# Weights and Toeplitz blocks as stationary operand, x moving in 512 columns, the farthest lag in fp32

**Profile.** How to read it: one execution, slowest core, us unless ns; L and a number is a source line. 1 busy time by engine, 2 the same in 40 slices (tenths; PEclk the granted TensorE clock), 3 DMA queues, 4 the chain that set the end, 5 groups by cost and what they waited for, 6 DMA issues and landing times.

```text
span 222.4 us, 4327 instructions
## 1 busy us (share of the span) xinstructions
PE 214.8 (97%) x1408; PEld 202.4 (91%) x1408; DVE 130.9 (59%) x304; ACT 101.9 (46%) x205; POOL 90.9 (41%) x125
## 2 busy tenths in 40 slices
PE   7799999899999999999999999999999999999995
PEld 2697999799999998999899999999999999999994
DVE  2578755665565566664525656556656666566663
ACT  4534223223438323324223236356777767767760
POOL 5357899900000789400000003324455465554640
PEclk9999999999999999999999999999999999999999
DMA  6989940000000000000005302102567677767743
GB/s 183 297 302 427 420 184 1 3 0 0 0 3 1 0 0 0 0 0 0 0 8 158 132 0 50 47 31 111 174 232 225 223 236 219 233 216 224 239 148 141
DMA packets 12975, 27.07 MB, mean 122 GB/s; under 512 B 2594, under 2 KB 3138, under 8 KB 12066
## 3 DMA queue, kind: packets, MB, share of 16 engines
q1 hardware_dynamic: 12962, 26.91, 35.9%
HBM read 18.43 MB, written 8.47 MB: 121 GB/s over the span
## 4 chain that ended last, share of the span: by engine, by line
PE 88%; DVE 4%; issue 3%; DMA 2%; ACT 1%; SPq 1%; DVEq 0%; ACTq 0%
PE y_ps L602 16%; PE y_ps L604 15%; PE y_ps L603 15%; PE y_ps L698 9%; PE y_ps L699 9%; PE y_ps L697 8%; PE turn_ps L582 7%; PE y_ps L590 3%; DMA x_all<-in_xt 2%; PE lowt_ps L609 2%; DVE xt_lo L743 1%; DVE low_sel L793 1%; ACT xt_hi L464 1%; PE turn_ps L671 1%; DVE low_prod L790 1%
## 5 line engine op out<-in xcount | busy, mean ns | idle before, releaser
L602 PE MATMUL y_ps<-w_hi,xt_hi 128*128 128x416 f32 (+1 forms) x240 | 79.1, 329 | 1.7 <-ACT xt_hi L464 1.2
L603 PE MATMUL y_ps<-w_lo,xt_hi 128*128 128x416 f32 (+1 forms) x240 | 76.0, 317 | 0.0
L604 PE MATMUL y_ps<-w_hi,xt_lo 128*128 128x416 f32 (+1 forms) x240 | 76.0, 316 | 0.0
L441 POOL TENSOR_TENSOR t_lo<-t_raw,t_hi 128x512 fp32r<-128x512 f32 x32 | 41.3, 1289 | 83.2 <-ACT t_hi L472 83.2
L602 PEld LDWEIGHTS y_ps<-w_hi,xt_hi 128*128 128x128 f32 x240 | 45.8, 191 | 3.1 <-issue 1.6
L495 ACT CAST low_stack<-lowt_ps 32x128 fp32r<-32x128 f32 x32 | 8.2, 255 | 83.1 <-PE lowt_ps L609 83.0
L603 PEld LDWEIGHTS y_ps<-w_lo,xt_hi 128*128 128x128 f32 x240 | 45.5, 190 | 0.2
L604 PEld LDWEIGHTS y_ps<-w_hi,xt_lo 128*128 128x128 f32 x240 | 45.3, 189 | 0.2
L697 PE MATMUL y_ps<-t_hi,xt_hi 128*128 128x512 f32 (+1 forms) x124 | 40.8, 329 | 0.0
L698 PE MATMUL y_ps<-t_lo,xt_hi 128*128 128x512 f32 (+1 forms) x124 | 40.0, 323 | 0.0
L743 DVE TENSOR_TENSOR xt_lo<-x_all,xt_hi 128x512 fp32r<-128x512 f32 x30 | 24.1, 804 | 26.7 <-ACT xt_hi L464 26.7
(11 more groups left out here) (125 smaller groups left out, 245.5 us busy)
## 6 DMA issues: line engine op xcount, KB each, us to landing
t_raw<-k_pad SPq DMA_DIRECT2D x32, 256.0 KB, 4.2
out<-x_slot SPq DMA_DIRECT2D x31, 256.0 KB, 3.1
x_all<-in_xt SPq DMA_DIRECT2D x7, 1024.0 KB, 8.6
w_raw<-in_wa SPq DMA_DIRECT2D x3, 336.0 KB, 6.0
x_all<-in_xt SPq DMA_DIRECT2D x2, 256.0 KB, 4.2
x_all<-in_xt SPq DMA_DIRECT2D x1, 512.0 KB, 7.3
out<-x_slot SPq DMA_DIRECT2D x2, 128.0 KB, 1.9
w_raw<-in_wa SPq DMA_DIRECT2D x1, 208.0 KB, 3.1
```

The source lines that it names most:

```text
L441: g.tensor_tensor(t_lo[:, slot, :], t_raw[:, slot, :], f32(t_hi[:, slot, :]), ALU.subtract).then_inc(t_lo_done, 1)
L602: mm(o, hi, w_hi[:, c, w], start=(c == 0), stop=False, skip_group_check=True)
L603: mm(o, hi, w_lo[:, c, w], start=False, stop=False, skip_group_check=True)
L604: return mm(o, lo, w_hi[:, c, w], start=False, stop=False, skip_group_check=True)
```

**Old kernel.**

| what | value |
|---|---|
| time, median of 3 runs | 224.54 us (224.41 to 229.7) |
| span of the profiled execution | 222.4 us |
| TensorE busy | 214.8 us, 97% |
| VectorE, ScalarE, GpSimd busy | 130.9, 101.9, 90.9 us |
| share of the chain of waits on TensorE | 88% |
| first product on x begins; first pass ends | 8.88 us; 146.6 us |
| GpSimd's factors of K, after the last Sin | 71.89 to 91.76 us |
| the product that makes K (TensorE) | 108.87 to 112.44 us |
| last predicated copy begins | 219.78 us |

**Reference program.**

```python
base = einsum('bsi,oi->bso', x, W)                       # W 512 x 512
low = einsum('bsi,bir->bsr', x, lora_A[labeler_index])   # 5 labels, rank 32
x = x + base + 0.5 * einsum('bsr,or->bso', low, lora_B_w)
K = 2.0 * einsum('hn,hnl->hl', Ct, exp(dtA * arange(512))).real   # 32 heads x 512
y = irfft(rfft(x, n=1024) * rfft(K, n=1024), n=1024)[..., :512] + x * D
x = x + y * (arange(512) < length)
```

**Change tried.** The operands of both passes change places: the weights (first pass) and 128 by 128 blocks of the Toeplitz matrix (second pass) are stationary, and x moves, in 512 columns. The first pass handles four heads at a time; its output has positions on partitions, so the transposes of the second pass and of the low-rank part are gone. The low products of a group come ahead of its other products. Label 0's low-rank part is folded into W at the start (four fp32 products with lora_B, added by VectorE), so four labels' differences fill 128 rows; VectorE selects among them by predicated copies. In the second pass the farthest of the four lags is one fp32 product of the unsplit block and the unsplit x. All loops are unrolled, and the host prepares and turns back the new layouts.

```diff
-        xt_hi = sb("xt_hi", [P, 2, L], F32R)
-        w_raw = sb("w_raw", [P, CH, WA])
-        low_stack = sb("low_stack", [3 * RANK, 2, P], F32R)
-        t_hi = sb("t_hi", [P, TR, L], F32R)
-        turn_ps = ps("turn_ps", [P, 2, L])
-        y_ps = [ps(f"y_ps{i}", [P, 2, L]) for i in range(2)] + [turn_ps]
-        lowt_ps = ps("lowt_ps", [P, 2, L])
+        xs = sb("xs", [P, 2, XS, L], F32R)
+        w_raw = sb("w_raw", [P, CH, L])
+        w_s = sb("w_s", [P, 2, CH, L], F32R)
+        a_s = sb("a_s", [P, 2, CH, P], F32R)
+        low_stack = sb("low_stack", [3 * RANK, 2, L], F32R)
+        t_raw = sb("t_raw", [P, TR, L])
+        t_s = sb("t_s", [P, 2, TS, L], F32R)
+        t_far = sb("t_far", [P, TS, P])
+        y_ps = [ps(f"y_ps{i}", [P, L]) for i in range(4)]
+        low_ps = [ps(f"low_ps{i}", [P, L]) for i in range(2)]
+        k_bank = ps("k_bank", [P, 2, L])
+        fold_ps = [low_ps[1][:], k_bank[:, 0, :], k_bank[:, 1, :], y_ps[3][:]]
...
+                g.tensor_tensor(t_s[:, 1, k % TS, :], t_raw[:, k % TR, ::-1], f32(t_s[:, 0, k % TS, :]),
+                                ALU.subtract).then_inc(t_lo_done, 1)
...
+            def stack_highs(g):
+                act.wait_ge(sel_done, g + 1)
+                if g >= 2:
+                    act.wait_ge(y_done, CH * (g - 1))
+                s.copy(low_stack[0:RANK, g % 2, :], low_sel[:]).then_inc(stack_hi, 1)
+                s.copy(low_stack[2 * RANK:3 * RANK, g % 2, :], low_sel[:]).then_inc(stack_hi, 1)
+            def split_t_hi(k):
+                act.wait_ge(t_load[k % TR], 16 * (k // TR + 1))
+                if k >= TS:
+                    act.wait_ge(y2_done, k - TS + 1)
+                s.copy(t_s[:, 0, k % TS, :], t_raw[:, k % TR, ::-1]).then_inc(t_hi_done, 1)
+                s.copy(t_far[:, k % TS, :], t_raw[:, k % TR, P - 1::-1]).then_inc(t_far_done, 1)
+            def split_x1_hi(h):
+                if h % GH == 0:
+                    act.wait_ge(y_act, 2 * (h // GH + 1))
+                    act.wait_ge(y_dve, 2 * (h // GH + 1))
+                if h < XS:
+                    act.wait_ge(x_used, G - 1 + h // GH)
+                else:
+                    act.wait_ge(y2_done, h - XS + 1)
+                s.copy(xs[:, 0, h % XS, :], x1_head(h)).then_inc(x1_hi_done, 1)
...
+            for g in range(1, G):
+                if g + 1 < G:
+                    split_x_hi(g + 1, 0)
+                    split_x_hi(g + 1, 1)
+                else:
+                    for h in range(2):
+                        split_t_hi(h)
+                        split_x1_hi(h)
+                stack_highs(g)
+                if g == FUNCS_G:
+                    act.wait_ge(k_args, 1)
+                    s.activation(half_a[:], half_a[:], ACT.Tanh).then_inc(k_funcs, 1)
+                    s.activation(mag, mag, ACT.Exp).then_inc(k_funcs, 1)
+                take_y(g, 0)
+                if g == FUNCS_G:
+                    s.activation(phase[:], phase[:], ACT.Sin, scale=2.0 * math.pi).then_inc(k_funcs, 1)
+                if g == KPROD_G:
+                    act.wait_ge(k_product, 1)
+                    s.copy(k_sb[:], k_ps).then_inc(k_out, 1)
+                if g == G - 1:
+                    for h in range(2, TS):
+                        split_t_hi(h)
+                        split_x1_hi(h)
+                take_y(g, 2)
+            for h in range(TS, H):
+                split_t_hi(h)
+                split_x1_hi(h)
...
-            def transposes(h, slot, ring):
-                pe.wait_ge(slot_full, h + 1)
-                if not (isinstance(h, int) and h < 2):
-                    pe.wait_ge(xt_lo_done, h + H - 1)
-                for c in range(CH):
-                    xc = slice(c * P, (c + 1) * P)
-                    last = nc.tensor.transpose(xt_ps[slot][:, xc], x_slot[:, ring, xc], ident[:])
-                last.then_inc(xt_done, 1)
-            def products(p, y, bank, c):
-                n = HALF if bank == 0 else WA - HALF
-                o = y_ps[y][:, bank, 0:n]
-                w = slice(bank * HALF, bank * HALF + n)
-                hi, lo = (t[p][:, c * P:(c + 1) * P] for t in (x_hi, x_lo))
-                mm(o, hi, w_hi[:, c, w], start=(c == 0), stop=False, skip_group_check=True)
-                mm(o, hi, w_lo[:, c, w], start=False, stop=False, skip_group_check=True)
-                return mm(o, lo, w_hi[:, c, w], start=False, stop=False, skip_group_check=True)
...
-            def pass2(h, u, ahead=True, last_b=False):
-                p = u % 2
-                if ahead:
-                    transposes(h + 1, 1 - p, (u + 1) % TR)
-                pe.wait_ge(xt_hi_done, h + H + 1)
-                pe.wait_ge(xt_lo_done, h + H + 1)
-                pe.wait_ge(t_hi_done, h + 1)
-                pe.wait_ge(t_lo_done, h + 1)
-                pe.wait_ge(y_read, h + H - 1)
-                for c in range(CH):
-                    o, t, xc = y2[p][:, 0:L - c * P], slice(c * P, L), slice(c * P, (c + 1) * P)
-                    mm(o, xt_hi[:, p, xc], t_hi[:, u, t], start=(c == 0), stop=False)
-                    mm(o, xt_hi[:, p, xc], t_lo[:, u, t], start=False, stop=False)
-                    last = mm(o, xt_lo[:, p, xc], t_hi[:, u, t], start=False, stop=(c == CH - 1))
-                    if last_b and c == 0:
-                        times_b(H - 1, 1, 1)
-                last.then_inc(y_done, 1)
...
+            def low_products(g, c, first, last):
+                o = low_ps[g % 2][:]
+                hi, lo = xs_part(0, g, c, c + 1), xs_part(1, g, c, c + 1)
+                mm(o, a_s[:, 0, c, :], hi, start=first, stop=False)
+                mm(o, a_s[:, 1, c, :], hi, start=False, stop=False)
+                return mm(o, a_s[:, 0, c, :], lo, start=False, stop=last)
+            def y_products(g, m, c, first):
+                o, w = y_ps[m][:], slice(m * P, (m + 1) * P)
+                hi, lo = xs_part(0, g, c, c + 1), xs_part(1, g, c, c + 1)
+                mm(o, w_s[:, 0, c, w], hi, start=first, stop=False)
+                mm(o, w_s[:, 1, c, w], hi, start=False, stop=False)
+                return mm(o, w_s[:, 0, c, w], lo, start=False, stop=False)
+            def times_b(g, m):
+                pe.wait_ge(stack_hi, 2 * g + 2)
+                pe.wait_ge(stack_lo, g + 1)
+                mm(y_ps[m][:], b_stack[:, m * P:(m + 1) * P], low_stack[:, g % 2, :],
+                   start=False, stop=True).then_inc(y_done, 1)
...
+            pe.wait_ge(fold_load, 32)
+            for c in range(CH):
+                rows = slice(c * RANK, (c + 1) * RANK)
+                last = mm(fold_ps[c], a0[rows, :], b_raw[rows, :], start=True, stop=True)
+            last.then_inc(folded, 1)
+            for c in range(CH):
+                pe.wait_ge(x_hi_done, c + 1)
+                pe.wait_ge(x_lo_done, c + 1)
+                pe.wait_ge(a_lo_done, 1 if c == 0 else 2)
+                last = low_products(0, c, c == 0, c == CH - 1)
+            last.then_inc(low_done, 1)
+            for i, c in enumerate(FOLD_ORDER):
+                pe.wait_ge(w_lo_done, i + 1)
+                for m in range(CH):
+                    if i == 0 and m == 3:
+                        pe.wait_ge(w_added, 2)
+                    last = y_products(0, m, c, i == 0)
+                    if i == CH - 1 and m == CH - 1:
+                        last.then_inc(x_used, 1)
+                    if i == CH - 1 and m > 0:
+                        if m == 1:
+                            pe.wait_ge(b_lo_done, 1)
+                        times_b(0, m - 1)
+            times_b(0, CH - 1)
+            for g in range(1, G):
+                if g == KPROD_G:
+                    pe.wait_ge(k_factors, 1)
+                    for n in range(NG):
+                        pq = phase[:, NQ + n * HG * LA:NQ + (n + 1) * HG * LA]
+                        mm(k_ps[:, n, :], pq, phase[:, n * HG * LB:(n + 1) * HG * LB], start=True,
+                           stop=False, skip_group_check=True)
+                        at_zero = k_ps[:, n, :].rearrange("p (h b) -> p h b", b=LB)[:, :, LB - 1]
+                        last = mm(at_zero, k_d[:, n * HG:(n + 1) * HG, :].rearrange("o h a -> o (h a)"),
+                                  k_one[:], start=False, stop=True, skip_group_check=True)
+                    last.then_inc(k_product, 1)
+                pe.wait_ge(x_hi_done, splits(g))
+                pe.wait_ge(x_lo_done, splits(g))
+                if g >= 2:
+                    pe.wait_ge(sel_done, g - 1)
+                for c in range(CH):
+                    last = low_products(g, c, c == 0, c == CH - 1)
+                last.then_inc(low_done, 1)
+                for m in range(CH):
+                    bank_free(g, m)
+                    for c in range(CH):
+                        last = y_products(g, m, c, c == 0)
+                    if m == CH - 1:
+                        last.then_inc(x_used, 1)
+                    if m == 1:
+                        times_b(g, 0)
```

(281 more changed lines are left out.)

428 lines of the change are left out of this document (146 added, 282 removed).

**After the run.** The kernel now needs 6.9% less time.

The changed kernel takes 208.5 us (median of 4 runs, 207.82 to 210.75) against 224.66 us (median of 4 runs, 224.41 to 229.7): a ratio of 0.931, 95% interval 0.924 to 0.939. The ratio is that of the fast runs; one of the four before, at 229.7 us, was a slow one. The profiled execution took 208.16 us, with a span of 206.3 us where it was 222.4.

The account below looks back on a forecast made before the run. TensorE was taken to bound the kernel before and after; first pass to 140 us, plus 61 us of second pass and 3 us of last blend and store, gave 204 us, range 195 to 214.

Parts of the forecast that it names:

- TensorE's own work sets the time: Both passes: the time is a sum of TensorE's work, which kept it busy 97% of the span before.
- Its rival: Second pass: ScalarE's in-order queue and transfers set 2.8 us a head, cold first group, about 232 us; chance of slower 0.06.
- foreseen for the transfers: Second pass: the DMA share would rise from 0.72 to about 0.86, staying just under TensorE.
- 1.95 us a head foreseen: Second pass: three products each of 512, 384 and 256 columns, about 1.6 us, plus the farthest lag, about 0.35 us.
- the farthest lag's fp32 product: Second pass: about 0.35 us, half of what 256 columns took and a little, no cheaper than three short products.
- 0.46 us of the old head: Second pass before: the transposes' part of a head's 2.32 us, forecast to go.
- end at 140 us foreseen: First pass: ends near 140 us, against 146.6 before.
- the forecast's 14.5 to 15.4: First pass: us for four heads, 64 instructions at 0.24 us or a little less, against 16.2 before.
- the 105 us foreseen: First pass: seven groups of four heads take about 105 us.
- 3.6 us as before: First pass, K's product: 3.6 us, after about 4 us waiting for GpSimd's factors, which took 20 us.
- not 27.5: First pass: the first group ends at 27.5 us, held up by the chain fold, add, split on VectorE.
- 61 and 3 us: Second pass and tail in the sum: 61 us for the pass, 3 us for the last blend and store.

**Why the kernel became faster, and by as much.**

**The main cause.** TensorE has less to do per head in the second pass, and it sets that pass: a head went from 2.32 to 1.80 us, and TensorE's products of that pass from 74.1 to 57.9 us. These 16.2 us are the whole gain (the span fell by 16.1 us). With the Toeplitz blocks stationary and x moving, x no longer has to be turned. With the four transposes of a head put back the head took 2.22 us, 13.4 us over the pass, and the kernel 224.12 us, about the time before the change (the other 2.2 us came from a wait in that run's first pass). The farthest lag as one fp32 product is the smaller part: with three split products in its place the head took 1.93 us, 4 us over the pass.

**The bound.** That TensorE's own work sets the time was right in the second pass. Its rival, that the other engines or the transfers take over, was near: VectorE rose from 18.45 to 30.00 busy us in 30, the DMA share from 0.71 to 0.86, as had been foreseen for the transfers; VectorE had not been costed at all. But with half of the predicated copy left out VectorE had 25.38 busy us and the head still took 1.80 us, and TensorE was busy 30.00 of 30 us both times.

**The second pass, 1.95 us a head foreseen, 1.80 measured.** The step that was mis-sized is the farthest lag's fp32 product, put at 0.35 us and said to be no cheaper than three short ones; it took 0.14 us from its start to the next product's, and was 0.13 us cheaper per head than those three. The price came from half of K's fp32 product of 256 columns, 0.63 us. In K's product these alternate with fp32 products of 8 columns, and even those took 0.31 us apiece; so that price could not be scaled by columns. That much of it was a cost of going from one kind of product to the other is likely, but no run here separates the two. The transposes had been read as 0.46 us of the old head; put back, they cost 0.42.

**The first pass, end at 140 us foreseen, 145.8 measured.** The price of its groups was right: 14.6 us for four heads, in the forecast's 14.5 to 15.4, against 16.2 before; the seven groups behind the first take about 2.5 us less than the 105 us foreseen. Two steps failed. K's product was put at "3.6 us as before" behind a wait of 4 us. The wait was 5.3 us, as GpSimd's factors took 21.9 us and not 20 (2.25 us of it GpSimd waited for a reciprocal in VectorE's queue); behind it the granted clock stood at 0.50, the lower of the two levels (1.2 GHz of 2.4), from 94.0 to 103.3 us, K's product took 6.7 us, and the next group lost another 1.3 us. And the first group ended at 29.8 us, not 27.5: TensorE waited 3.06 us there for the third block of W, which stood behind the label masks and the low-rank selection in VectorE's queue, and again ran at half the clock behind that wait (0.51 from 21.9 to 24.8 us). In the runs whose edits come later in the kernel the same group ended between 28.4 and 29.8 us, so up to 1.4 us of this miss varies from run to run. Filling the wait for the factors with products on zeros brought the time from 208.5 to 204.15 us while K's product started no more than 0.5 us earlier. So the clock's part alone is about 4 us. The Trainium skill ("TensorE: Matmul & The Clock Gate", "What's actually happening") has two clock levels and a fall to the lower one when TensorE idles; the trace agrees, with 1.00 before the 5.3 us of idling and 0.50 behind it.

**Where the first pass's gain went.** Seven groups at 1.6 us less are about 11 us; the pass ended less than 1 us earlier. Part was lost in the first group, which ended at 29.8 us, where the fifth head's products had begun at 25.3 us before. Most of the rest was lost at K's product, a wait of 5.3 us and about 4 us of half clock: GpSimd began the factors at 72.0 us, no sooner than before (71.9), they came at 93.9 us, and TensorE was there at 88.7, so the product stood one group too early for them. With K's product moved one group on, and the last group's low-rank selection put ahead of the second pass's first heads in ScalarE's and VectorE's queues, the second pass began at 136.4 us and the kernel took 198.8 us. With the product moved alone it took 204.95 us, because those heads then waited for K's windows with TensorE behind them.

**Sum.** Foreseen 204 us, measured 208.5. The first pass was put about 6 us too short. The second pass and its tail were put about 3.5 us too long: 61 and 3 us, against 57.9 and 2.6 (32 heads at 1.95 us are 62 us, but 61 went into the sum). And the 1.9 us by which the time exceeds the profiled span (208.16 and 206.3 us) had no term. That the total missed by only 4.5 us is partly luck, as these errors have opposite signs.

**What to carry to other kernels.**

When operands change places so that a result comes out in the layout the next stage wants, price the transposes that go: here they were 0.42 of the 0.52 us saved per head, more than the 0.13 us of the cheaper farthest lag. A steady gain on the busiest engine brings forward its next meeting with a slower side chain; check what it waits for there and what its clock does behind the wait, since the half clock cost about 4 us on top of the wait's 5.3. In in-order queues, an operation that waits for memory holds up all that stands behind it, so put what the busiest engine needs next ahead of it.

**What the hardware showed that was not expected.**

A subtraction of two operands in SBUF (128x512, fp32) on VectorE took 0.69 us at the start, where GpSimd stood idle, and 1.16 us in the second pass beside GpSimd's subtraction of the same size. In order of time, VectorE's alone, one that begins ahead of GpSimd's, and two that begin behind it:

```profile
5.81 0.69 DVE L676 TENSOR_TENSOR xs<-x_all,xs 128x512 fp32r<-128x512 f32 x1 [0.17 <-ACT xs L429]
...
132.03 0.68 DVE L721 TENSOR_TENSOR xs<-x_all,xs 128x512 fp32r<-128x512 f32 x1
132.48 1.36 POOL L410 TENSOR_TENSOR t_s<-t_raw,t_s 128x512 fp32r<-128x512 f32 x1 [1.58 <-ACT t_s L458]
133.16 1.23 DVE L721 TENSOR_TENSOR xs<-x_all,xs 128x512 fp32r<-128x512 f32 x1 [0.46 <-ACT xs L470]
...
170.17 1.29 POOL L410 TENSOR_TENSOR t_s<-t_raw,t_s 128x512 fp32r<-128x512 f32 x1 [0.51 <-ACT t_s L458]
...
170.85 1.16 DVE L721 TENSOR_TENSOR xs<-x_all,xs 128x512 fp32r<-128x512 f32 x1
```

The same instruction took 0.68 us when it began 0.45 us ahead of GpSimd's, and 1.23 or 1.16 us when it began 0.68 us behind. In the kernel before, with the same work on GpSimd, one operand came from PSUM and it took 0.69 us. The Trainium skill ("SBUF — State Buffer", "Who interferes with whom") says that a VectorE operation with two SBUF inputs contends with GpSimd's reads, and that the second one waits until the first is done. The trace agrees that the one that begins second is slowed, but not by quite the whole wait: it ends 0.55 us behind GpSimd's end at 171.46 us, where it needs 0.69 us alone. No run here took GpSimd's work away, so the cause rests on these overlaps.

An fp32 product of 128 columns took 0.14 us, but the next product, of 512 columns, then took 0.31 us from start to start where it takes 0.23 to 0.24 behind another of its kind. Behind the three split products of 128 columns it took 0.28 us, so only a small part of that belongs to fp32. The three took 0.06, 0.11 and 0.11 us: the second and the third took about half as long as a product of 512 columns, not a quarter.
